# Row maxima of the attention scores searched for two heads at once, in two row groups of TensorE

## The edit

A search now serves two heads. `kst` and `qst` have 128 rows. For two heads of each group of four the 72 product rows stay at 0 to 71, for the other two they start at row 64 and the last eight are put at rows 0 to 7, with the maxima and ones at rows 8 to 10 and zeros up to 63. A search takes 64 of the 72 rows of each head (the product of the two lowest parts is left out of the search, not of the scores): one matmul in rows 0 to 63 and one in rows 64 to 127, into two neighbouring banks, which one VectorE instruction reduces. The scores of the second kind of head contract over 128 rows. The ring has two slots of two banks in place of three banks, a gate and an up product take one slot together, and there are two score banks in place of three. The turn of the maxima, their split and their copy also handle two heads at once. GpSimd sets the zeros at the start of the projection stage (in both layers), the loads of the ones wait for that and are eight instead of one, and the first expert weights are loaded ahead of them. The constants of the order are halved with the number of searches.

```diff
@@ -1623,12 +1623,12 @@
 
 
     def __init__(self, ps, sem, size, entries):
-        self.banks, self.size = ps("ring", [P, size, CH]), size
+        self.banks, self.size = ps("ring", [P, size, 2, CH]), size
         self.filled, self.emptied = sem("ring_filled"), sem("ring_emptied")
         self.at = {e: i for i, e in enumerate(entries)}
 
-    def bank(self, entry):
-        return self.banks[:, self.at[entry] % self.size, :]
+    def pair(self, entry):
+        return self.banks[:, self.at[entry] % self.size, :, :]
 
     def wait_free(self, pe, entry):
         if self.at[entry] >= self.size:
...
@@ -1685,10 +1686,11 @@
             c, r = divmod(k, self.NB)
             if c == 0 and r % self.part == 0:
                 pe.wait_ge(self.w_in[r // self.part], 16)
-            for i, entry in enumerate((("gate", k), ("up", k))):
-                ring.wait_free(pe, entry)
-                pe.matmul(ring.bank(entry), self.w[:, r, i, :], self.xn[:, c * CH:(c + 1) * CH],
-                          start=True, stop=True).then_inc(ring.filled, 1)
+            entry = ("both", k, None)
+            ring.wait_free(pe, entry)
+            for i, signal in enumerate((self.gate_mm, ring.filled)):
+                pe.matmul(ring.pair(entry)[:, i, :], self.w[:, r, i, :], self.xn[:, c * CH:(c + 1) * CH],
+                          start=True, stop=True).then_inc(signal, 1)
         j = k - self.LAG
         if j >= 0:
             c, r = divmod(j, self.NB)
...
@@ -1698,7 +1700,7 @@
             if self.is_weighted(j):
                 pe.wait_ge(self.hid_ready, self.weighted(j + 1))
             else:
-                ring.wait_emptied(pe, ("up", j))
+                ring.wait_emptied(pe, ("both", j, None))
             if r == 0 and c > 0:
                 pe.wait_ge(self.g_ready, c)
             src = self.hid if self.is_weighted(j) else self.prod
...
@@ -1722,19 +1724,21 @@
     def vector(self, dve, ring, k):
 
         if k < self.N:
+            entry = ("both", k, None)
             dve.wait_ge(self.th_ready, k + 1)
             if k >= 2:
-                ring.wait_emptied(dve, ("up", k - 2))
+                ring.wait_emptied(dve, ("both", k - 2, None))
             dve.scalar_tensor_tensor(out=self.sg[:, k % 2, :], in0=self.th[:, k % 2, :], scalar=1.0,
-                                     in1=ring.bank(("gate", k)), op0=ALU.add, op1=ALU.mult).then_inc(ring.emptied, 1)
-            ring.wait_filled(dve, ("up", k))
-            ring.wait_emptied(dve, ("gate", k))
+                                     in1=ring.pair(entry)[:, 0, :], op0=ALU.add, op1=ALU.mult
+                                     ).then_inc(self.sg_ready, 1)
+            ring.wait_filled(dve, entry)
+            dve.wait_ge(self.sg_ready, k + 1)
             if k >= 2:
                 if self.is_weighted(k - 2):
                     dve.wait_ge(self.hid_ready, self.weighted(k - 1))
                 else:
                     dve.wait_ge(self.down_mm, k - 1)
-            dve.scalar_tensor_tensor(out=self.prod[:, k % 2, :], in0=ring.bank(("up", k)), scalar=0.5,
+            dve.scalar_tensor_tensor(out=self.prod[:, k % 2, :], in0=ring.pair(entry)[:, 1, :], scalar=0.5,
                                      in1=self.sg[:, k % 2, :], op0=ALU.mult, op1=ALU.mult).then_inc(ring.emptied, 1)
 
     def vector_sum(self, dve, k):
...
@@ -1807,31 +1811,55 @@
 class Stacks:
 
 
-
+    SEARCH = 64
 
     def __init__(self, io, sb, sem, scratch, queries):
         self.io, self.scratch, self.queries = io, scratch, queries
-        self.k = sb("kst", [ROWS + NPART, NH, L], BF16)
-        self.q = sb("qst", [ROWS + NPART, NH, queries], BF16)
+        self.k = sb("kst", [P, NH, L], BF16)
+        self.q = sb("qst", [P, NH, queries], BF16)
         self.loaded = [sem(f"stacks{hg}") for hg in range(NH // GH)]
-        self.ones_in = sem("ones_in")
-        self.count = (NPART + NPART * NPART) * 16
+        self.ones_in, self.blank = sem("ones_in"), sem("blank")
+        self.count = (4 + 7) * 16
+
+    def upper(self, h):
+
+        return h % GH >= GH // 2
+
+    def search_rows(self, h):
+        return slice(self.SEARCH, 2 * self.SEARCH) if self.upper(h) else slice(0, self.SEARCH)
+
+    def score_rows(self, h):
+        return slice(0, P) if self.upper(h) else slice(0, ROWS + NPART)
+
+    def maxima_row(self, h):
+        return HD if self.upper(h) else ROWS
+
+    def gpsimd_blank(self, pool):
+
+        for t in (self.k, self.q):
+            heads = t[0:self.SEARCH, :, :].rearrange("p (g j h) t -> p g j (h t)", j=2, h=GH // 2)[:, :, 1, :]
+            pool.memset(heads, 0.0).then_inc(self.blank, 1)
+
+    def heads(self, hg, side):
+        return slice(hg * GH + side * GH // 2, hg * GH + (side + 1) * GH // 2)
+
+    def move(self, queue, hg, tile, scratch, n, side, start, repeat, first, rows):
+
+        heads = self.heads(hg, side)
+        src = bass.AP(scratch.tensor, (first * NH + heads.start) * n, [[0, repeat], [NH * n, rows], [1, GH // 2 * n]])
+        dst = tile[start:start + repeat * rows, heads, :].rearrange("r h t -> r (h t)")
+        queue.dma_start(dst, src).then_inc(self.loaded[hg], 16)
 
     def load_queries(self, queue, hg):
 
-        heads, queries, rows = slice(hg * GH, (hg + 1) * GH), self.queries, NPART * HD
-        src = bass.AP(self.scratch[0].tensor, hg * GH * queries, [[NH * queries, rows], [1, GH * queries]])
-        for b in range(NPART):
-            queue.dma_start(self.q[b * rows:(b + 1) * rows, heads, :].rearrange("r h t -> r (h t)"), src
-                            ).then_inc(self.loaded[hg], 16)
+        for side, start, repeat, first, rows in ((0, 0, 3, 0, 24), (1, 64, 2, 0, 24), (1, 112, 1, 0, 16), (1, 0, 1, 16, 8)):
+            self.move(queue, hg, self.q, self.scratch[0], self.queries, side, start, repeat, first, rows)
 
     def load_keys(self, queue, hg, part):
 
-        heads = slice(hg * GH, (hg + 1) * GH)
-        src = bass.AP(self.scratch[1].tensor, (part * HD * NH + hg * GH) * L, [[NH * L, HD], [1, GH * L]])
-        for b in range(NPART):
-            rows = slice((part * NPART + b) * HD, (part * NPART + b + 1) * HD)
-            queue.dma_start(self.k[rows, heads, :].rearrange("r h t -> r (h t)"), src).then_inc(self.loaded[hg], 16)
+        spots = ((0, 24 * part, 3), (1, 64 + 24 * part, 3)) if part < 2 else ((0, 48, 3), (1, 112, 2), (1, 0, 1))
+        for side, start, repeat in spots:
+            self.move(queue, hg, self.k, self.scratch[1], L, side, start, repeat, HD * part, HD)
 
     def load(self, queue, hg):
 
@@ -1840,7 +1868,13 @@
             self.load_keys(queue, hg, part)
 
     def sync_ones(self, sp):
-        sp.dma_start(self.k[ROWS:ROWS + NPART, :, :], self.io["ones_rows"]).then_inc(self.ones_in, 16)
+        sp.wait_ge(self.blank, 2)
+        for hg in range(NH // GH):
+            for side, row in ((0, ROWS), (1, HD)):
+                heads = self.heads(hg, side)
+                sp.dma_start(self.k[row:row + NPART, heads, :], self.io["ones_rows"][:, heads, :]).then_inc(self.ones_in, 16)
+
+    ONES = NH // GH * 2 * 16
 
 
 class Values:
...
@@ -1888,8 +1922,8 @@
         with nc.Block() as block:
             @block.sync
             def _(sp):
+                side.load(sp, 0, EARLY_PARTS)
                 stacks.sync_ones(sp)
-                side.load(sp, 0, EARLY_PARTS)
                 split.sync_move(sp, stacks)
 
             @block.tensor
...
@@ -1941,6 +1975,7 @@
 
             @block.gpsimd
             def _(pool):
+                stacks.gpsimd_blank(pool)
                 values.gpsimd(pool)
 
 
...
@@ -2086,13 +2122,14 @@
 
 
 
-LAST_PAUSE = 4
+LAST_PAUSE = 2
 LEAD_ROWS = 2
 WEIGH_LAG = 3
 
 
-LEAD_PLAIN = (4, 1, 20)
-LEAD_ROTARY = (4, 2, 3)
+LEAD_PLAIN = (2, 1, 10)
+LEAD_ROTARY = (2, 2, 2)
+PG = GH // 2
 
 
 def attention_order(n_pass, widths, tiles, side_steps, lead_slot, lead_weight, lead_start):
...
@@ -2103,15 +2140,15 @@
 
 
     finds, ends = [], []
-    heads = n_pass * GH
-    for n in range(heads):
+    pairs = n_pass * PG
+    for n in range(pairs):
         for i, tile in enumerate(tiles):
             if n > 0 and i == min(lead_slot, len(tiles) - 1):
                 finds.append(("turn", n - 1, None))
             finds.append(("tile", n, tile))
         ends.append(len(finds))
-    finds += [None] * LAST_PAUSE + [("turn", heads - 1, None)]
-    lead = finds.index(("turn", GH - 1, None)) + 1
+    finds += [None] * LAST_PAUSE + [("turn", pairs - 1, None)]
+    lead = finds.index(("turn", PG - 1, None)) + 1
     groups = len(widths)
     order, found, slots = [], 0, 0
 
...
@@ -2181,15 +2218,15 @@
             if end > half * CH:
                 tiles.append((qt, half, half * CH, end))
     lows = [kt // HALVES * P if causal else 0 for kt in range(KT)]
-    RING, NSC = 3, 3
+    RING, NSC = 2, 2
 
     DIVIDE = (1, 2)
     with stage(nc, "a" + tag) as (sb, ps, sem):
         kst, qst = stacks.k, stacks.q
-        mx = sb("mx", [P, GH, QC, 2])
 ```

(113 more changed lines are left out.)

4 lines of the change are left out of this document (2 added, 2 removed).

## The program it belongs to

```python
# third layer, attention
keys = jnp.einsum('bthk,hik->bthi', xd, tokeys) * scale
queries = jnp.einsum('bthk,hik->bthi', xd, toqueries) * scale
values = jnp.einsum('bthk,hik->bthi', xd, tovalues)
dot = jnp.einsum('bqhs,bkhs->bhqk', queries, keys)
attn = jax.nn.softmax(dot, axis=-1)
out = jnp.einsum('bhqk,bkhs->bqhs', attn, values).reshape(b, t, e)
# fourth layer, attention
scores = jnp.einsum('bhqd,bhkd->bhqk', q, k) * scale
scores = jnp.where(causal[None, None], -jnp.inf, scores)
attn = jax.nn.softmax(scores, axis=-1)
out = jnp.einsum('bhqk,bhkd->bhqd', attn, v)
# experts beside either: down(silu(gate(x)) * up(x) * routing weight)
# each layer: x = x + attention(layernorm(x)) * silu(experts(layernorm(x)))
```

## Where the time went without the edit

| | before |
|---|---|
| time, median of 3 | 1230.18 us |
| the profiled execution, span of its slowest core | 1242.4 us |
| TensorE matmul busy in it | 1057.0 us (85%) |
| VectorE busy | 733.9 us (59%) |
| ScalarE busy | 494.3 us (40%) |
| GpSimd busy | 295.5 us (24%) |
| 352 search matmuls | 139.1 us busy |
| 352 maxima of VectorE | 218.7 us busy |
| 384 exponentials | 184.6 us busy |

### Profiler output for the unedited kernel

How to read it: one execution, slowest core, us unless ns; L and a number is a source line. 1 busy time by engine, 2 the same in 40 slices (tenths; PEclk the granted TensorE clock), 3 DMA queues, 4 the chain that set the end, 5 groups by cost and what they waited for, 6 DMA issues and landing times. The chain is left out here.

```text
span 1242.4 us, 12350 instructions; the slowest of 8 cores (1211.8 to 1242.4 us)
## 1 busy us (share of the span) xinstructions
PE 1057.0 (85%) x4002; PEld 430.0 (35%) x4002; DVE 733.9 (59%) x1122; ACT 494.3 (40%) x831; POOL 295.5 (24%) x409
## 2 busy tenths in 40 slices
PE   7685777689899999999998357999999676799995
PEld 4231222256334344434445112333332142344432
DVE  4688999957333333333333645888897174566633
ACT  5255343240322433343334014666666541144451
POOL 2246777550000000000000012233232010443421
PEclk9776777888888899999998556999999977899997
DMA  4301000030510000000002780000000056500000
GB/s 118 70 0 27 0 0 1 0 120 1 181 60 1 1 1 0 1 1 0 1 1 67 147 174 9 5 6 6 6 5 7 10 142 147 216 1 6 6 5 15
DMA packets 20840, 48.56 MB, mean 39 GB/s; under 512 B 8481, under 2 KB 11162, under 8 KB 18402
## 3 DMA queue, kind: packets, MB, share of 16 engines
q1 hardware_dynamic: 19240, 47.62, 14.6%
q0 software_dynamic: 1536, 0.16, 0.1%
HBM read 42.87 MB, written 3.16 MB: 37 GB/s over the span
## 5 line engine op out<-in xcount | busy, mean ns | idle before, releaser
L2391 DVE TENSOR_REDUCE a_mx<-a_ring 128x1 f32<-128x512 f32 x352 | 218.7, 660 | 73.7 <-PE a_ring L2297 58.0
L2357 ACT ACTIVATE a_prob<-a_score 128x512 f32<-128x512 f32 (+3 forms) x384 | 184.6, 546 | 121.4 <-PE a_score L2314 81.3
L1363 DVE TENSOR_TENSOR f_hid<-f_pw,f_sg 128x512 f32<-128x512 f32 x160 | 106.9, 689 | 208.6 <-PE f_pw L1211 106.4
L1304 ACT ACTIVATE f_sg<-f_pg 128x512 f32<-128x512 f32 x162 | 96.2, 597 | 200.8 <-PE f_pg L1251 200.7
L2297 PE MATMUL a_ring<-e_kst,e_qst 72*128 72x512 bf16 x352 | 139.1, 407 | 32.3 <-DMA e_qst<-scratch2q 18.7
L2314 PE MATMUL a_score<-e_qst,e_kst 75*128 75x512 bf16 (+3 forms) x384 | 133.2, 362 | 26.4 <-DMA e_qst<-a_mrow 21.0
L1220 PE MATMUL f_acc<-f_hid,f_late 128*128 128x512 f32 x216 | 115.2, 617 | 0.2 <-DVE f_hid L1363 0.2
L1251 PE MATMUL f_pg<-xn,f_late 128*128 128x512 f32 x216 | 113.1, 606 | 1.9 <-ACT f_sg L1304 1.9
L741 POOL TENSOR_TENSOR ms_hc<-ms_hs,ms_c_sb 128x1024 f32<-128x1024 f32 x30 | 98.4, 3299 | 33.4 <-DVE ms_hs L763 33.4
L763 DVE TENSOR_TENSOR_SCAN ms_hs<-ms_decay,ms_drive 128x1024 f32<-128x1024 f32 x32 | 104.2, 3294 | 0.0
L1853 POOL MEMSET vst<- 128x2048 f32 x2 | 3.6, 1804 | 418.0 <-POOLq L64 418.0
(11 more groups left out here) (355 smaller groups left out, 1345.0 us busy)
## 6 DMA issues: line engine op xcount, KB each, us to landing
e_w<-in_e_w SPq DMA_DIRECT2D x10, 768.0 KB, 10.4
f_late<-in_e_w SPq DMA_DIRECT2D x6, 1152.0 KB, 15.4
wide<-table SPq DMA_DIRECT2D x24, 256.0 KB, 14.4
e_early<-in_e_w SPq DMA_DIRECT2D x3, 1152.0 KB, 13.5
e_kst<-scratch2k SPq DMA_DIRECT2D x36, 64.0 KB
e_qst<-scratch2q SPq DMA_DIRECT2D x12, 192.0 KB
e_kst<-scratch3k SPq DMA_DIRECT2D x36, 64.0 KB
wide<-table SPq DMA_DIRECT2D x16, 128.0 KB, 3.6
```

The lines of the kernel that those rows point to most:

```text
L1304: act.activation(sg[:, k % BUF, :], pg[:, k % 2, :], ACT.Silu).then_inc(sg_ready, 1)
L1363: dve.tensor_tensor(hid[:, k % BUF, :], pw[:, r % QUAD, :], sg[:, k % BUF, :], ALU.mult).then_inc(hid_ready, 1)
L2357: act.activation(prob[:, g % 2, hh, lows[g]:CH], score[:, n % NSC, 0:CH - lows[g]], ACT.Exp, scale=scale).then_inc(prob_ready, 1)
L2391: dve.tensor_reduce(mx[:, hh, qt, half:half + 1], slot[:, 0:k1 - k0], AX.X, ALU.max).then_inc(ring.emptied, 1)
```

## A guess before measuring

The prediction took TensorE to bound both attentions, busy for all 40 us of each window. Its terms -2 +4 -6 +6 summed to about +2, so 1232 us, in a range of 1214 to 1248.

## Timing with the edit

Run time went up by 6.3%.

The changed kernel takes 1306.9 us, the median of five runs (1306.0 to 1321.28), against 1229.4 for the kernel before in the same comparison: a ratio of 1.0628, 95% interval 1.0613 to 1.0643. It is 77.5 us slower.

The account below looks back on a forecast made before the run.

Parts of the forecast that it names:

- the +2: Whole kernel: sum of -2, +4, -6 and +6 us, about 2 us slower, so 1232 us; chance of slower 0.46.
- four small terms: First attention's 56 rows -2 us, its last eight rows +4, causal attention -6, blanking with loads of ones +6.
- Search time halves: Both attentions, TensorE: if two row groups of 64 really overlap, searches take half the time, some 0.44 us less per row.
- The third score bank takes it back: First attention: scores wait for exponentials, TensorE's saving turns into waiting; 56 rows gain 0 to 5 us, last eight lose 4.
- the forecast chain: One row with two score banks: 0.48 + 0.52 + 0.52 + 0.06 + 0.31 + 1.0, 2.9 us; a row took about 2.95.
- The three steady terms: First attention's 56 rows -2 us, its last eight rows without searches +4, causal attention's 24 rows -6.
- The term for the fourth layer: Causal attention: shorter exponentials, expert matmuls fill the waits; 24 rows gain about 0.25 us each, 6 us.
- Blanking and ones: Ahead of each attention: GpSimd memsets of 7.2 us each delay first stores, eight loads of ones follow; two stages lose 6 us.
- The rival that was named: Both attentions: blanking is quick, expert matmuls fill the new waits, most saved search time stays, 1216 us; chance of faster 0.37.

## Afterwards

### Why the prediction was wrong

The prediction said 1232 us, in a range of 1214 to 1248, and slower by 2. It was slower, by 77.5 us. That the sign came out right was luck: the +2 was what was left of four small terms, which missed by 6 to 17 us where they could be measured, and the largest cost was in none of them.

**What it left out: how the stacks are loaded.** The sum had four terms (steady part of the third layer, its last rows, steady part of the fourth, blanking with the ones), and none for the loads' new form. That is the step that failed, and the main cause of the outcome: the change folds three copies of a block of rows into one DMA with a repeated source. With that form alone put into the kernel before, the kernel took 1291.4 us against 1252.9 beside it, 38.5 us and so half of the 77.5, and the stretches from the start of attention to the first weighted expert block grew by 48.2 us, as much as in the changed kernel. The DMA engines were 0.21 busy during the loads, where they had been 0.74, and three transfers ran at once where there had been twelve or eight. The first search came later, and the routing table, issued behind the loads on the same queue, much later; GpSimd stood idle for 40.96 us until the table was there, with the split of the maxima behind that wait. Issuing each copy as a DMA of its own again gave back 41 to 46 us on the even cores, and only 22 to 24 on the odd ones, where an issue took 0.46 us in place of 0.34. The diff showed the form, and the trace before showed the engines 0.74 busy during the loads and GpSimd idle for 27.36 us until the table came: a change of a transfer that something waits for needs a term of its own.

**Search time halves.** Right: with the two matmuls of a pair in separate row groups they take 0.39 us together, about as long as one took before (0.38), and TensorE's busy time for searches fell from 139.1 to 70.9 us. Kept from overlapping they took 0.60 and the steady parts, from the first weighted expert block to the last tanh, grew by 4.7 and 1.4 us.

**The third score bank takes it back.** The mechanism was right and the size too small. With two banks the third score waits for the first exponential, and the forecast chain was 2.9 us from one sum to the next, no longer than a row. 3.27 was measured, because one pair of searches stands behind the sum, where ScalarE has nothing to do, and adds its 0.32 us. With two score banks in the kernel before and nothing else changed, the median row of the third layer took 3.30 us in place of 3.15 and the two layers 23.5 us more. The rows without searches at the end of the third layer went from 2.46 to 2.94 us, which is the 0.5 us that was forecast for each. The three steady terms summed to -4 (-2, +4 and -6); measured were +7.8 in the third layer, with two rows fewer in it (about +14 row for row), and +11.3 in the fourth, 19.1 together. The term for the fourth layer had the wrong sign: with two score banks alone it already grew by 6.7 us, so expert matmuls did not fill all the waits; the cause of the other 4.6 stays open.

**Blanking and ones.** The duration was right (7.2 us forecast for a memset, 6.92 measured), the price too low: 6 us forecast, 13.5 us measured in the two projection stages. It counted only the stores that wait for the zeros and the loads of ones. GpSimd's memset also held up VectorE, whose cast took 5.99 us in place of 0.69. With the zeros written as half as many f32 the memset took 3.50, the cast 0.70, and 9.9 us of the two layers came back. The Trainium skill, "SBUF — State Buffer", section "Who interferes with whom", states that a VectorE cast or `tensor_scalar` that reads and writes SBUF in its fast modes takes a port pair shared with GpSimd, and that the second of the two to start waits for the whole of the first; the trace agrees, with a cast and a `tensor_scalar` of VectorE that both end as a memset ends.

So of the 81.8 us that the two layers lost, loads and lead are 48.3 (48.2 with the loads' form alone), the steady part 19.1, and the projections 13.5; the medians of the stretches add up to 80.9. The rival that was named, most of the saved search time staying saved for 1216 us, did not come about either: with the loads and the zeros both repaired the kernel was still at a ratio of 1.034 to the kernel before.

### What to carry to other kernels

When a diff folds several transfers into one, look at the outermost step of both sides before counting the issues saved: three copies in one DMA moved at 82 GB/s where three DMAs had moved at 124, and what paid for it stood far behind on the same queue. A buffer taken from one loop to double another is priced by the loop that loses it: follow one item from the producer through the consumer to the release, and add whatever stands bare between the last release and the next start. And a fill by an engine that is idle is not free: here two instructions of VectorE took as long as the fill beside them. Where cores differ, give the stretches of the cores that set the time, as a median over two groups belongs to neither. And a cut between stretches that falls at a wait needs a count of the rows on either side.

### What the runs showed of the hardware

- DMAs whose source repeats three times had three transfers under way at once and kept 0.21 of the engines busy at 82 GB/s, with rows of 8 KB; in the changed kernel, with rows of 4 KB and some loads that repeat twice, it was 0.21 and 77 GB/s. A transfer of 8 KB took 0.31 us with three at once and 0.76 with mostly twelve.
- SyncE took 0.46 us for each plain load of keys on the odd cores and 0.34 on the even ones. At 25 for a group the odd cores' engines were 0.43 busy, the even ones' 0.52 to 0.56, and the two layers took 588 us there against 567: the issues set the pace.
- GpSimd blanks by elements, not by bytes: 64 x 8192 bf16 took 6.92 us, the same bytes as 64 x 4096 f32 took 3.50.
- VectorE's cast of 1024 f32 took 5.99 us beside a memset of GpSimd and 0.69 or 0.70 without one; ScalarE's activations in the same stretch kept their 1.02.
- One maximum over two banks (1024 columns) took 1225 ns, two over one bank each 681 each.
- Two bf16 matmuls of 512 columns in row groups 0 to 63 and 64 to 127 took 0.39 us together, with the next matmul 0.32 us behind the first one's start; with overlapping rows they took 0.60.
